# The FFN of a fused SSM-kernel, attention and FFN layer: output columns in pieces of 384, 384 and 400 in place of 512, 512 and 144

## The diff under test

The 1168 columns of `w_all` are cut at 384 and 768: two pieces of 384 columns in banks 0 and 1, and a third of 400 columns in bank 2, which holds base columns 768 to 1023 (`bR[:, 0:256]`), then the 128 of A (256 to 383) and the router's 15 (384 on). Each FFN block still takes nine matmuls. The bias matmul of the third piece covers 256 columns and comes behind the first matmul of its group. The third piece's group ends before the router's work; its base part is added to `HB` by a call of its own (`final_first`), and its lora product is a group of its own, started anew in bank 2 at columns 256 to 511, and added by `final(0)`. So `HB` gets four additions per tile (256, 256, 384 and 384 columns) where there were two of 512. `turn_h` also waits for the first of them, and `route` of the next tile for the second. The lists of calls of PE, DVE, ACT and POOL are in a new order.

The diff, without POOL's list and without some waits whose counts follow (`o=2` to `o=3`, `fin=2` to `fin=4`):

```diff
     HALF = HID // 2
+    PIECES = ((0, 384), (384, 768), (768, 1024))
+    LA, LR = 256, 384
     BCP = 48
...
-        bO = banks[0:2]
+        bO = banks[0:3]
         bR = banks[2]
+        LORA = (2, 0, 1)
         bK = banks[3]
...
-                   rt=1, sm=NSM, se=1, hw=1, trh=1, hwe=1, hwl=1, o=2, fin=2)
+                   rt=1, sm=NSM, se=1, hw=1, trh=1, hwe=1, hwl=1, o=3, fin=4)
...
+                    exp_decays()
                     keep_xs()
-                    exp_decays()
-                    keep_h(0, 0)
-                    keep_h(0, 1)
                     squares(0)
                     squares(1)
-                    weights_high()
                     conv_first(0)
                     conv_first(1)
                     norm_y(0)
                     norm_y(1)
+                    keep_h(0, 0)
+                    keep_h(0, 1)
+                    keep_y()
+                    weights_high()
+                    exp_router()
                     keep_h(1, 0)
                     keep_h(1, 1)
-                    keep_y()
-                    exp_router()
                     gated_hi()
                     conv_first(2)
                     keep_bc()
                     scale_bc(1)
+                    scale_bc(2)
                     exp_dt()
-                    scale_bc(2)
                     scale_bc(3)
+                    scale_bc(4)
                     norm_1()
-                    scale_bc(4)
                     scale_bc(5)
+                    keep_turned(0)
                     scale_bc(6)
-                    keep_turned(0)
-                    silu_z()
                     keep_w()
                     norm_2()
                     keep_turned(1)
+                    silu_z()
+                    split_hi(0)
                     silu_x()
-                    split_hi(0)
...
-                            inc(TT(LG[:, :], bR[:, P:P + NR], rbias[:, :], ALU.add), "sm")
+                            inc(TT(LG[:, :], bR[:, LR:LR + NR], rbias[:, :], ALU.add), "sm")
...
-                            inc(STT(HW[:, :].rearrange("p (e r) -> p e r", e=NE), bR[:, 0:P].rearrange("p (e r) -> p e r", e=NE),
+                            inc(STT(HW[:, :].rearrange("p (e r) -> p e r", e=NE), bR[:, LA:LR].rearrange("p (e r) -> p e r", e=NE),
...
-                    def final(h):
+                    def final(n):
                         if E:
-                            wait(dve, te, o=h + 1)
-                            c = slice(HALF * h, HALF * (h + 1))
-                            inc(TT(HB[:, 1 - p, c], bO[h][:, :], HB[:, 1 - p, c], ALU.add), "fin")
+                            wait(dve, te, o=n + 1)
+                            c0, c1 = PIECES[LORA[n]]
+                            part = bR[:, LA:512] if LORA[n] == 2 else bO[LORA[n]][:, 0:c1 - c0]
+                            inc(TT(HB[:, 1 - p, c0:c1], part, HB[:, 1 - p, c0:c1], ALU.add), "fin")
+
+                    def final_first():
+
+                        if E:
+                            wait(dve, te, rt=1)
+                            c0, c1 = PIECES[2]
+                            inc(TT(HB[:, 1 - p, c0:c1], bR[:, 0:LA], HB[:, 1 - p, c0:c1], ALU.add), "fin")
                     kernel_p()
                     gram(0)
                     gram(1)
-                    kernel_sum()
                     gram_forth()
                     gram_sum()
+                    skip_scale()
                     mix_matrix()
-                    shift_real()
-                    skip_scale()
-                    shift_sum()
+                    kernel_sum()
                     add_skip()
                     times_z()
+                    shift_real()
+                    shift_sum()
                     mean_square()
                     conv(1, 0)
                     conv(1, 1)
                     conv(2, 0)
+                    router(0)
                     conv(2, 1)
                     conv(3, 0)
                     conv(3, 1)
+                    conv(4, 0)
+                    router(1)
+                    gated_a()
+                    conv(4, 1)
+                    router(2)
+                    gated_b()
+                    router(3)
+                    layer_out()
                     stats_1(0)
-                    gated_a()
-                    router(0)
+                    gated_lo()
+                    conv(5, 0)
                     stats_1(1)
-                    router(1)
-                    layer_out()
-                    gated_b()
                     stats_1(2)
-                    conv(4, 0)
-                    router(2)
-                    gated_lo()
-                    stats_1(3)
-                    router(3)
-                    conv(4, 1)
-                    conv(5, 0)
                     router(4)
-                    router(5)
                     softplus(0)
                     softplus(1)
+                    stats_1(3)
                     residual(0)
-                    router(6)
+                    router(5)
+                    stats_2(0)
                     softplus(2)
                     shift_1()
                     softplus(3)
+                    router(6)
+                    residual(1)
+                    stats_2(1)
                     router(7)
-                    stats_2(0)
-                    residual(1)
+                    final_first()
+                    stats_2(2)
                     softplus(4)
-                    stats_2(1)
+                    router(8)
+                    stats_2(3)
                     softplus(5)
                     softplus(6)
-                    conv(5, 1)
-                    stats_2(2)
                     softplus(7)
+                    shift_2()
                     softplus(8)
-                    router(8)
                     softplus(9)
+                    weighted_lo()
                     softplus(10)
                     softplus(11)
-                    stats_2(3)
-                    conv(6, 0)
                     softplus(12)
-                    shift_2()
-                    conv(6, 1)
                     split_decays(0)
-                    weighted_lo()
                     split_decays(1)
                     decays_forth(0)
+                    conv(5, 1)
+                    conv(6, 0)
+                    final(0)
+                    conv(6, 1)
+                    final(1)
+                    split_lo(0)
                     decays_forth(1)
-                    split_lo(0)
-                    final(0)
-                    final(1)
+                    final(2)
                     split_lo(1)
...
-                    def ffn(c0, c1, bank, ks, last=None):
+                    def ffn(c0, c1, bank, ks, start, last=None):
 
                         for k in ks:
                             for n, (xs_, ws) in enumerate(((XHI, w_hi), (XHI, w_lo), (XLO, w_hi))):
                                 ins = mm(bank[:, 0:c1 - c0], xs_[:, 1 - p, k, :], ws[:, k, c0:c1],
-                                         start=(c0 == HID and k == 0 and n == 0), stop=(last == k and n == 2))
+                                         start=(start and k == 0 and n == 0), stop=(last == k and n == 2))
+                                if start and k == 0 and n == 0:
+                                    mm(bank[:, 0:LA], row_sel[:, :], base_bias[:, c0:c0 + LA], start=False, stop=False)
                         return ins
 
                     def route(a, b):
@@ -1403,33 +1418,35 @@
                                 if isinstance(i, int) and te == 0:
                                     pe.wait_ge(w_rest, len(RAW))
                                 wait(pe, te, xlo=2)
-                                wait(pe, te - 1, hwl=1)
-                            ins = ffn(HID, FW, bR, range(a, b), last=KC - 1)
+                                wait(pe, te - 1, fin=LORA.index(2) + 2)
+                            ins = ffn(PIECES[2][0], FW, bR, range(a, b), True, last=KC - 1)
                             if b == KC:
                                 inc(ins, "rt")
 
                     def bases(h, a, b):
                         if E:
+                            c0, c1 = PIECES[h]
                             if a == 0:
                                 if isinstance(i, int) and te == 0:
                                     pe.wait_ge(w_rest, len(RAW))
                                 wait(pe, te, xlo=2)
-                                wait(pe, te - 1, fin=h + 1)
-                                mm(bO[h][:, :], row_sel[:, :], base_bias[:, HALF * h:HALF * (h + 1)], start=True, stop=False)
-                            ffn(HALF * h, HALF * (h + 1), bO[h], range(a, b))
+                                wait(pe, te - 1, fin=LORA.index(h) + 2)
+                                mm(bO[h][:, 0:c1 - c0], row_sel[:, :], base_bias[:, c0:c1], start=True, stop=False)
+                            ffn(c0, c1, bO[h], range(a, b), False)
 
                     def turn_h():
```

(80 more changed lines are left out.)

## What the kernel has to compute

```python
h = tok(log_dt, x, B, inv_A_real, A_imag)                 # 2 Re sum_n C_n exp(dtA_n * l), l < 1024
h = concat([cls_tok, h], axis=1)
h = h + attn(layernorm(h))                                # 1024 -> 128, gelu, two-way SSM block twice, 128 -> 1024
h = h + ffn(layernorm(h))

def ffn(x):                                               # x: [.., 1024]
    base_out = x @ base_W.T + base_b                      # 1024 -> 1024
    logits = x @ router_W.T + router_b                    # 1024 -> 15
    probs = softmax(logits)
    topk_p, topk_i = top_k(probs, 8)
    w = sum over k of topk_p * onehot(expert_map[topk_i]) # weight of each of 8 experts
    h = einsum('btd,erd->bter', x, A)                     # 8 experts x rank 16 = 128 columns
    lora = einsum('bter,eor->bto', h * w[..., None], B) * 2.0
    return base_out + lora
```

## The kernel as it stood

| quantity | value |
|---|---|
| median of 3 executions | 2307.01 us |
| the profiled execution | 2308.55 us, span 2306.8 us |
| PE busy | 2118.9 us (92%) in 13871 matmuls |
| PEld busy (weight loads, overlapping) | 1768.9 us (77%) |
| DVE busy | 1818.3 us (79%) in 4943 instructions |
| ACT busy | 1504.4 us (65%) |
| POOL busy | 1108.2 us (48%) |
| the FFN's three matmul groups (one line, 512 and 144 columns together) | 623.1 + 554.7 + 554.1 us, 1560 matmuls each |
| DMA | 136.91 MB, 59 GB/s over the span |
| mean granted TensorE clock | 0.978 of full speed |

### Profiler output for the unedited kernel

One profiled execution on the slowest core, in us unless ns is written; L12 is line 12 of the kernel. 1 busy time (PEld: TensorE's weight loads), 2 busy tenths in 40 slices (PEclk: granted clock), 3 DMA queues, 4 the chain that ended last, 5 costly groups with the idle time before them and its releaser, 6 DMA issues.

```text
span 2306.8 us, 50715 instructions
## 1 busy us (share of the span) xinstructions
PE 2118.9 (92%) x13871; PEld 1768.9 (77%) x13871; DVE 1818.3 (79%) x4943; ACT 1504.4 (65%) x2844; POOL 1108.2 (48%) x1291
## 2 busy tenths in 40 slices
PE   0256999999999999999999999999999999999998
PEld 0144788888888888888888888888888888887776
DVE  7466788888888888888888888888888888888763
ACT  4365676666766667666776667676666766667552
POOL 6664544445444455444554445544455444454331
PEclk9966999999999999999999999999999999999999
DMA  5201112222112221122211222212222112221211
GB/s 170 63 15 39 56 41 63 66 66 66 42 57 66 66 66 49 50 66 66 66 57 42 66 66 66 66 36 64 66 66 66 40 59 66 66 67 37 64 40 34
DMA packets 79029, 136.91 MB, mean 59 GB/s; under 512 B 10560, under 2 KB 52288, under 8 KB 78976
## 3 DMA queue, kind: packets, MB, share of 16 engines
q1 hardware_dynamic: 77536, 130.45, 18.9%
q10 hardware_dynamic: 1440, 5.83, 0.6%
HBM read 59.51 MB, written 76.74 MB: 59 GB/s over the span
## 4 chain that ended last, share of the span: by engine, by line
issue 43%; PE 23%; DVE 12%; POOL 12%; ACT 4%; DVEq 1%; POOLq 1%; ACTq 0%
PE bank L1502 5%; PE bank L1396 5%; POOL CB L784 4%; DVE NF L1125 4%; POOL XD L728 3%; PE bank L1457 3%; DVE NF L1131 2%; PE bank L1430 2%; DVE VB L1083 2%; ACT XHI L812 2%; POOL RS L762 1%; PE bank L1432 1%; POOL RS L741 1%; PE bank L1431 1%; DVE CX L1031 1%
## 5 line engine op out<-in xcount | busy, mean ns | idle before, releaser
L1396 PE MATMUL bank<-w_hi,XHI 128*128 128x512 f32 (+1 forms) x1560 | 623.1, 399 | 0.0
L1396 PE MATMUL bank<-w_lo,XHI 128*128 128x512 f32 (+1 forms) x1560 | 554.7, 356 | 0.0
L1396 PE MATMUL bank<-w_hi,XLO 128*128 128x512 f32 (+1 forms) x1560 | 554.1, 355 | 0.0
L1031 DVE SCALAR_TENSOR_TENSOR CX<-bank,cw,CX 128x252 f32<-128x252 f32 (+5 forms) x804 | 335.6, 460 | 72.1 <-ACT CX L827 72.1
L784 POOL TENSOR_TENSOR CB<-CB,CM 48x252 f32<-48x252 f32 (+5 forms) x402 | 293.1, 729 | 156.9 <-ACT CM L812 146.1
L812 ACT ACTIVATE T<-bank 64x512 f32<-64x512 f32 x256 | 151.4, 591 | 319.1 <-PE bank L1492 314.3
L1396 PEld LDWEIGHTS bank<-w_hi,XLO 128*128 128x128 f32 x1560 | 295.6, 189 | 47.0
L1396 PEld LDWEIGHTS bank<-w_hi,XHI 128*128 128x128 f32 x1560 | 296.6, 190 | 41.0
L1396 PEld LDWEIGHTS bank<-w_lo,XHI 128*128 128x128 f32 x1560 | 296.8, 190 | 40.6
L1492 PE MATMUL bank<-VB,W 128*128 128x256 f32 x512 | 147.4, 411 | 91.8 <-DVE W L1096 89.9
L741 POOL TENSOR_TENSOR RS<-VE,half_neg 128x1 f32<-128x1 f32 x65 | 35.8, 551 | 353.9 <-DVE VE L1223 353.9
(11 more groups left out here) (257 smaller groups left out, 5185.0 us busy)
## 6 DMA issues: line engine op xcount, KB each, us to landing
carried<-T SPq DMA_DIRECT2D x65, 512.0 KB, 4.5
T<-carried SPq DMA_DIRECT2D x65, 512.0 KB, 3.9
out<-HB SPq DMA_DIRECT2D x129, 256.0 KB, 3.1
XTC<-in_x SPq DMA_DIRECT2D x64, 128.0 KB, 3.5
w_raw<-in_w_all ACTq DMA_DIRECT2D x8, 584.0 KB, 11.2
tables<-tab SPq DMA_DIRECT2D x8, 560.0 KB, 4.1
TB<-tables SPq DMA_DIRECT2D x64, 70.0 KB, 3.0
carried<-U SPq DMA_DIRECT2D x65, 64.0 KB, 3.6
```

The costliest lines, as they stand in the source:

```text
L1031: inc(STT(CX[:, c, :, s:CS], src[:, :, 0:CS - s], cw[:, c, k:k + 1], CX[:, c, :, s:CS], ALU.mult, ALU.add), "conv")
L1396: ins = mm(bank[:, 0:c1 - c0], xs_[:, 1 - p, k, :], ws[:, k, c0:c1], start=(c0 == HID and k == 0 and n == 0), stop=(last == k and n == 2))
```

## Timing with the edit

New time over old: 0.9964, so close to no change.

The changed kernel takes 2297.2 us (median of 7 executions, 2296.73 to 2299.46) against 2307.01 us before, a ratio of 0.9964 with a 95% interval of 0.9953 to 0.9975: shorter by 0.4%, where 2249 us had been forecast. Before, seven executions lay between 2302.82 and 2310.21 us, so the two spreads do not touch: the gain is real and small.

The account below looks back on a forecast made before the run. TensorE was taken to bound the long middle part: 1.1 us less in each of 65 iterations takes 70 us off 2307 us, some 10 to 15 us come back for waits, giving 2249 us, between 2225 and 2285.

Parts of the forecast that it names:

- The sum for the pieces: FFN matmuls on TensorE: 13.7 us per iteration before, 12.5 to 12.6 after; 1.1 us less, 70 us over 65 iterations.
- the allowance for waits: TensorE at the next tile's route and before going on in bank 2: some 10 to 15 us given back in all.
- VectorE's idle time: VectorE, 29 us in 171 to spare: takes two more additions per iteration, some tenths of a us.
- The case named for the other side: New orders: TensorE waits 1.8 us per iteration for VectorE or ScalarE, ending at about 2352 us; chance of slower 0.07.

## Looking back

### Why the gain came out at 10 us and not at 58

**The sum for the pieces was right with the new lists.** The forecast was that, on a TensorE that is always busy, 384 and 400 columns cost 0.17 to 0.18 us each, and that dropping the 144-column matmuls, which cost as much as 256 columns, saves 1.1 us per iteration. The matmuls start 0.175 and 0.18 us apart. With the new lists and the old pieces an iteration takes 31.71 us with no wait; with the new pieces and `decay_sums` moved back it takes 31.52 us, of which 0.95 us are waits, so 30.57 us of work. The difference is 1.14 us. With the old lists the same subtraction gives less: 31.88 us with 0.09 us of waits, against 32.61 us with 1.62 us, which is 0.80 us; where the rest stays was not looked into. That 144 columns cost no less than 256 goes with the Trainium skill, TensorE: Matmul & The Clock Gate, section LDWEIGHTS (loading the stationary operand), which gives a weight load as its columns over 1.2 in ns; an estimate from it for 128 columns is 107 ns, and the trace has starts 110 ns apart.

**The step that failed is the allowance for waits.** The forecast took back 10 to 15 us in all, for two things: the next tile's first matmuls standing one step nearer to the last split of their input, and the additions that must have emptied bank 2 before TensorE goes on in it. It named the right place and mis-sized it, and it put the clock at nothing. The waits and the clock together took about 1.8 us per iteration, 86 us over the 48 iterations in the middle, more than the pieces gave. Per iteration: 0.87 us for the second half of the FFN's split input (XLO), 0.21 us for the weighted product of the experts (HW), and the rest of 32.36 - 30.57 us, 0.7 us, for the clock; for the additions no wait of TensorE is listed. The clock's part can be read directly too: iterations without a half-clock stretch take 31.6 us, those with one 33.2 us, and they nearly alternate. So the loop got slower, by 0.48 us per iteration, with less work in it.

**The main cause** is that VectorE delivers XLO, the low part of the FFN's input, too late: its new list has `decays_forth(1)` (a product of decay factors for the SSM block) between the two calls that split that input, and there two GpSimd instructions make it take 2.12 us in place of 0.68 us. Moved behind the second split, that one call gives 2232.2 us in place of 2297.2 us; with only `decay_sums` put back ahead of the matmul that waits, the kernel takes 2251.7 us; with VectorE's list as it is and only GpSimd's `kernel_q` moved away from it, the call takes 1.09 us and the kernel 2241.6 us (one execution), so most of the 65 us hangs on the hold-up and not on the call's place. All three kernels have the new pieces and neither the wait for XLO nor half-clock stretches in the loop, so neither of these belongs to the pieces by themselves. What is left at 2232.2 us, 0.38 us per iteration for Mt (the mixing matrix that VectorE makes a few calls behind the split) and 0.24 us for HW, is why even that kernel is at 31.12 us and not at 30.5 us.

**VectorE's idle time was taken for room.** The forecast said that VectorE had 29 us of 171 to spare and could take two more additions. VectorE works through a fixed list, and its idle time before the change stood in front of calls that waited for ScalarE or GpSimd (1.8 us for the squares and 0.9 us for the first convolution step in one iteration). It could not be filled by what stands behind them. With the new pieces and the old lists the kernel took 2351.6 us, slower than before: TensorE was ready earlier and waited 1.62 us per iteration for three results of VectorE (HW, its split transpose HWS, and the gated output GT). An engine at 83% was, through its order, as close to the limit as the one at 99%.

**The case named for the other side was the right mechanism, at the right size partly by luck.** It said that the new orders might leave TensorE waiting 1.8 us once per iteration for VectorE or ScalarE, and end at 2352 us. The loss per iteration was of that size, but only 1.08 us of it were waits, in two places; the rest was the clock, which it did not name. That the total still came out below the time before is owed to parts that the forecast did not price: the start-up, 25.3 us shorter, and the last iterations, 8 us shorter. The new lists with the old pieces show the same start-up (first expert selection at 241.5 us, against 266.7 us before and 265.3 us with the pieces alone). Which call of the lists shortens it was not tried.

**How GpSimd holds up VectorE.** `decays_forth` multiplies two tensors that both lie in SBUF. With the new lists its second call took 0.68 us with GpSimd idle, 1.09 us beside one instruction of GpSimd, 2.12 us beside two and 3.40 us beside three in a row, and whenever it was held it ended 0.54 to 0.56 us behind the last of them; so its time also goes with the moment at which it starts (1.56 us beside one that had started 0.05 us before, in the kernel with the new lists and the old pieces). In the kernel before it was not held for the whole run (VectorE, both calls in one row, and GpSimd):

```profile
1104.24 2.13 DVE L1285 TENSOR_TENSOR RF<-m_lt,AS 128x512 fp32r<-128x512 f32 x2
1107.05 0.69 DVE L1279 TENSOR_TENSOR XLO<-bank,XHI 128x512 fp32r<-128x512 f32 x1 [0.68 <-ACT XHI L812]
```

```profile
1104.39 1.43 POOL L768 TENSOR_TENSOR RB<-m_gt,AS 128x512 fp32r<-128x512 f32 x1 [0.83 <-DVE AS L1297]
1105.78 1.03 POOL L784 TENSOR_TENSOR CB<-CB,CM 48x232 f32<-48x232 f32 x1
1106.78 1.04 POOL L768 TENSOR_TENSOR RB<-m_gt,AS 128x512 fp32r<-128x512 f32 x1
```

There the second call ended at 1106.37, 0.55 us behind the first instruction (1105.82), and it was the second instruction that took longer: 1.03 us, against 0.59 us where VectorE does not multiply beside it. So VectorE can get in between two instructions of GpSimd; what decides whether it does was not settled. In that list the hold-up cost nothing, as the split behind it waited 0.68 us for ScalarE anyway. The split itself, with one operand in PSUM, took 0.69 us there beside a running GpSimd. The Trainium skill, SBUF — State Buffer, section Who interferes with whom, states that a VectorE instruction with two SBUF inputs contends with a GpSimd instruction that reads SBUF, and that the second to issue is blocked for the whole of the first. These runs agree on the blocking; but with the new lists the call was held not for one instruction of GpSimd but for a run of two or three back to back, and there the measurement decides.

### What to carry to other kernels

When the busiest engine gets faster, look at what its partners deliver to it, in their order, and not at their busy share: for each wait of the busiest engine follow the list of the engine that releases it, and ask which call stands in front of the one that is needed. On VectorE, a product of two SBUF tensors that is not urgent goes behind what TensorE waits for, and away from a row of GpSimd instructions; in this kernel that was worth 65 us. And a change of pieces and lists in one is judged by both halves alone: here pieces alone gave 1.019, lists alone 0.989, and both with one call moved 0.968.

### What was not expected of the hardware

Starting `decays_forth(1)` 1.3 us earlier in relation to GpSimd's `decays_back(1)` made it 1.3 us longer (3.40 against 2.12 us), as it then met three of them and ended behind the last; the whole kernel went from 2297.2 to 2499.7 us. And a short standstill can come with a loss larger than itself: 0.87 us of waiting behind a row of small matmuls came with 3.41 us at 1.2 GHz in every second iteration, 1.55 us each time. But 0.73 us of waiting at another place, in front of the matmuls that need Mt, left the clock full, and so did waits of up to 1.0 us with the old lists and the new pieces. What tells these apart was not settled, nor why the same wait brings the drop only in every second iteration. That the drops follow from the wait rests on their place right behind it, and on their absence in all three kernels in which the wait is gone.
